# The first two expert blocks start inside the last two attention units

### What does this kernel compute?

```python
x = x + attention(layernorm(x), ctx, mask)            # softmax(QK'/sqrt(128)) V, masked
xf = rms_norm(layernorm(x)); w = softmax(top2(xf @ w_router.T))
up = xf @ w_up[expert].T                               # 128 -> 512, for each token and choice
h = up[:, :256] * silu(up[:, 256:])
out = x + sum_of_2(w * (h @ w_down[expert].T))         # 256 -> 128
```

### What does the change do?

The first blocks' owners are loaded, and blocks 0 and 1 turned, between the value products of unit 30. Step 0 comes ahead of the last slot, which is written out anew for each engine and holds step 1's parts. The low up weights are the last of the three up products and are waited for there. On VectorE the normalisation of unit 31 moves behind block 4's split.

```diff
-            for m in range(NB + 3):
+            step(0)
+            last_slot()
+            late(1)
+            for m in range(2, NB + 3):
                 step(m)
-                if m == 0:
-                    slot(PAIRS - 1, 3)
                 late(m)
...
 ScalarE, even_slot:
                     prep_xt(*((i, 1) if k == 0 else (i + 1, 0)))
+                if u == UNITS - 2:
+                    split_up_weights(i)
                 if is_unit(u):
                     copy_probs_t(u, 0)
                     copy_probs_t(u, 1)
...
-                if k == 2 and is_unit(u):
+                if k == 2 and is_unit(u + 2):
                     split_up_weights(i)
+                if u == UNITS - 2:
+                    block_xt(0)
                 if is_unit(u + 1):
                     exp_unit(i, k + 1)
...
 ScalarE, before_steps and last_slot:
-                for m in range(AHEAD):
+                for m in range(1, AHEAD):
                     block_xt(m)
+            def last_slot():
+                u = UNITS - 1
+                norm_unit(u - 2)
+                copy_turned_row(u - 2)
+                copy_probs_t(u, 0)
+                add_skip(u - 2)
+                copy_probs_t(u, 1)
+                block_xt(1 + AHEAD)
+                block_tanh(1)
+                copy_probs_t(u, 2)
+                copy_o(u)
+                second_gate(u - 2)
...
 VectorE, even_slot:
                     last_probs_t(i, k)
+                if u == UNITS - 2:
+                    split_block(0)
+                    split_up_weights(i)
                 if is_unit(u - 2):
                     best(i, k - 2)
...
-                if u == UNITS - 2:
-                    split_up_weights(i)
...
 VectorE, step, before_steps, last_slot and late (post_sum(i, 3) to gates_second(i, 1) are last_post):
                 if is_block(m + AHEAD):
                     split_block(m + AHEAD)
+                if m == 2:
+                    last_post()
                 if is_block(m):
-                    dve.wait_ge(s_th, m + 1)
...
+                    block_hidden(m)
...
-                for m in range(AHEAD):
+                for m in range(1, AHEAD):
                     split_block(m)
+            def last_slot():
+                i = PAIRS - 1
+                post_sum(i, 2)
+                post(i, 2)
+                gates_sum(i, 0)
+                ln2_stats(i, 2)
+                gates_hot(i, 0)
+                ln2_moments(i, 2)
+                gates_first(i, 0)
+                ln2_var(i, 2)
+                gates_second(i, 0)
+                split_block(1 + AHEAD)
+                block_hidden(1)
+                best(i, 1)
+                best_index(i, 1)
+                last_probs_t(i, 3)
+                best_difference(i, 1)
+                best_number(i, 1)
+                find_places(B - 3)
...
-                if m == 1:
-                    post_sum(i, 3)
...
-                    gates_second(i, 1)
...
 TensorE, even_slot:
                     times_ctx(i, k, 0)
+                if u == UNITS - 2:
+                    pe.wait_ge(s_owner, 1)
+                    load_owners(0)
+                if is_unit(u):
                     times_ctx(i, k, 1)
                 if is_unit(u - 2):
                     route(i, k - 2)
+                if u == UNITS - 2:
+                    first_blocks()
                 if is_unit(u):
                     times_ctx(i, k, 2)
                     times_ctx(i, k, 3)
...
 TensorE, block_up (out of step), first_blocks and last_slot:
-                    products = ((xt_high, wup_high), (xt_high, wup_low), (xt_low, wup_high))
+                products = ((xt_high, wup_high), (xt_low, wup_high), (xt_high, wup_low))
                 for n, (rows, weights) in enumerate(products):
+                    if m == 0 and n == 2:
+                        pe.wait_ge(s_wup_low, E)
...
-            def before_steps():
+            def first_blocks():
                 pe.wait_ge(s_wdn, 16 * E)
-                pe.wait_ge(s_wup_low, E)
+                pe.wait_ge(s_wup_high, E)
                 pe.wait_ge(s_max, UNITS)
-                pe.wait_ge(s_owner, 1)
-                load_owners(0)
                 for m in range(AHEAD):
                     turn_block(m)
+            def before_steps():
+                pass
+            def last_slot():
+                i = PAIRS - 1
+                attend(UNITS - 2)
+                turn(i, 3, 0)
+                turn_row(UNITS - 3)
+                turn(i, 3, 1)
+                turn_block(1 + AHEAD)
+                block_up(1)
+                turn(i, 3, 2)
+                route(i, 1)
+                times_ctx(i, 3, 0)
+                turn(i, 3, 3)
+                times_ctx(i, 3, 1)
+                times_ctx(i, 3, 2)
+                rank_batch(B - 3)
+                times_ctx(i, 3, 3)
```

More of the change, by code:

```diff
@@ L369, in is_block, with run @@
             return not isinstance(m, int) or 0 <= m < NB
-        def run(eng, slot, before_steps, step, late):
+        def run(slot, before_steps, step, last_slot, late):
             for u in range(UNITS - 1):
@@ L820, in block_xt, with block_tanh @@
                 act.activation(xt_high[:, m % (AHEAD + 1)], ps[:, rows_bank(m), 0:P], ACT.Copy).then_inc(s_xt_high, 1)
+            def block_tanh(m):
+                act.wait_ge(s_up, m + 1)
+                wait(act, s_sg, m - 1)
+                act.activation(th[:, m % 2], ps[:, 2 + m % 2, H:H2], ACT.Tanh, scale=0.5).then_inc(s_th, 1)
             def before_steps():
-                for m in range(AHEAD):
+                for m in range(1, AHEAD):
                     block_xt(m)
+            def last_slot():
[10 more added lines that the diff above has]
+                second_gate(u - 2)
             def step(m):
@@ L829, in step @@
                 if is_block(m):
-                    act.wait_ge(s_up, m + 1)
-                    wait(act, s_sg, m - 1)
-                    act.activation(th[:, m % 2], ps[:, 2 + m % 2, H:H2], ACT.Tanh, scale=0.5).then_inc(s_th, 1)
+                    block_tanh(m)
                 if is_block(m - 2):
@@ L864, in late @@
                     second_gate(UNITS - 1)
-            run(act, slot, before_steps, step, late)
+            run(slot, before_steps, step, last_slot, late)
             for n in range(FIRST_CHUNKS):
@@ L1337, in add_base, with block_hidden, last_post @@
                                   ALU.add).then_inc(s_final, 1)
+            def block_hidden(m):
+                dve.wait_ge(s_th, m + 1)
+                dve.scalar_tensor_tensor(sg[:, m % 2], th[:, m % 2], 1.0, ps[:, 2 + m % 2, H:H2], ALU.add,
+                                         ALU.mult).then_inc(s_sg, 1)
+                dve.wait_ge(s_sg, m + 1)
+                wait(dve, s_ht, m - 1)
+                dve.scalar_tensor_tensor(hid[:, m % 2], sg[:, m % 2], 0.5, ps[:, 2 + m % 2, 0:H], ALU.mult,
+                                         ALU.mult).then_inc(s_h, 1)
+            def last_post():
+                i = PAIRS - 1
+                post_sum(i, 3)
+                post(i, 3)
+                gates_sum(i, 1)
+                ln2_stats(i, 3)
+                gates_hot(i, 1)
+                ln2_moments(i, 3)
+                gates_first(i, 1)
+                ln2_var(i, 3)
+                gates_second(i, 1)
             def step(m):
@@ L1385, in late @@
                     find_places(B - 2)
-            run(dve, slot, before_steps, step, late)
+            run(slot, before_steps, step, last_slot, late)
             for n in range(2 * len(CHUNKS)):
@@ L1608, in expert, with block_up @@
                 return pe.snap(owner_regs[m % (2 * CH)], min_val=0, max_val=E - 1)
+            def block_up(m):
+                e = expert(m)
+                pe.wait_ge(s_xt_low, m + 1)
+                wait(pe, s_h, m - 1)
+                products = ((xt_high, wup_high), (xt_low, wup_high), (xt_high, wup_low))
+                for n, (rows, weights) in enumerate(products):
+                    if m == 0 and n == 2:
+                        pe.wait_ge(s_wup_low, E)
+                    last = pe.matmul(ps[:, 2 + m % 2], rows[:, m % (AHEAD + 1)],
+                                     weights[:, bass.ds(e, 1)].rearrange("p a h -> p (a h)"), start=n == 0,
+                                     stop=n == len(products) - 1)
+                last.then_inc(s_up, 1)
+                if m % CH == CH - 1 and is_block(m + 1):
+                    load_owners(m + 1)
             def step(m):
@@ L1616, in step @@
                 if is_block(m):
-                    e = expert(m)
-                    pe.wait_ge(s_xt_low, m + 1)
-                    wait(pe, s_h, m - 1)
-                    products = ((xt_high, wup_high), (xt_high, wup_low), (xt_low, wup_high))
[L1622 to L1629, removed]
+                    block_up(m)
                 if is_block(m - 2):
@@ L1678, in late @@
                     rank_batch(B - 2)
-            run(pe, slot, before_steps, step, late)
```

(1 more changed line is left out.)

### What did one profiled run look like?

One profiled execution on the slowest core, in us unless ns is written; L12 is line 12 of the kernel. 1 busy time (PEld: TensorE's weight loads), 2 busy tenths in 40 slices (PEclk: granted clock), 3 DMA queues, 4 the chain that ended last, 5 costly groups with the idle time before them and its releaser, 6 DMA issues.

```text
span 398.0 us, 10027 instructions
## 1 busy us (share of the span) xinstructions
PE 368.8 (93%) x2634; PEld 341.5 (86%) x2634; DVE 319.5 (80%) x1354; ACT 272.1 (68%) x646; POOL 221.0 (56%) x377
## 2 busy tenths in 40 slices
PE   6599999999999999999999999779999999999940
PEld 6499999999999999999999999768877788888830
DVE  3858889889899898898898899766777777777684
ACT  3247867867867877877877766656676677787730
POOL 6103213565575575476476565437777776666660
PEclk9689999999999999999999999998999999999985
DMA  6894484484584674664763751311333443333767
GB/s 212 248 323 121 147 292 132 156 285 136 198 269 134 216 246 143 231 228 142 249 215 141 262 163 42 89 30 53 82 84 100 115 109 98 92 82 94 265 252 225
DMA packets 57846, 66.65 MB, mean 167 GB/s; under 512 B 5920, under 2 KB 49200, under 8 KB 57792
## 3 DMA queue, kind: packets, MB, share of 16 engines
q1 hardware_dynamic: 51520, 55.15, 44.6%
q0 software_dynamic: 4320, 8.92, 6.6%
q10 hardware_dynamic: 1952, 1.94, 1.4%
HBM read 53.88 MB, written 12.11 MB: 166 GB/s over the span
## 4 chain that ended last, share of the span: by engine, by line
PE 86%; DVE 5%; issue 3%; DMA 2%; POOL 1%; ACT 1%; DVEq 0%; ACTq 0%; POOLq 0%; SPq 0%
PE ps L1468 24%; PE ps L1433 18%; PE ps L1623 13%; PE ps L1450 11%; PE ps L1651 7%; PE ps L1640 3%; PE ps L1596 2%; PE ps L1419 2%; PE ps L1495 2%; DVE base_all L1336 1%; DMA attention<-parts 1%; DVE attention L1330 1%; PE ps L1488 1%; PE ps L1478 1%; PE ps L1413 1%
## 5 line engine op out<-in xcount | busy, mean ns | idle before, releaser
L1468 PE MATMUL ps<-attention,ctx_sb 128*128 128x128 f32 (+1 forms) x832 | 107.6, 278 | 0.0
L1468 PEld LDWEIGHTS ps<-attention,ctx_sb 128*128 128x128 f32 (+1 forms) x832 | 99.0, 192 | 0.0
L654 POOL DMA_INDIRECT parts<-mbias,blk_x x71 | 70.0, 986 | 30.4 <-ACT mbias L847 20.4
L581 POOL DMA_INDIRECT rows_in<-kept,place x64 | 72.5, 1134 | 17.6 <-issue 17.6
L726 ACT ACTIVATE attention<-ps 128x512 f32<-128x512 f32 x96 | 55.5, 597 | 19.8 <-PE ps L1450 19.8
L1450 PE MATMUL ps<-ident,attention 128*128 128x128 f32 (+1 forms) x416 | 64.0, 276 | 0.4 <-ACT attention L726 0.4
L548 POOL TENSOR_TENSOR rstd<-ve,minus_half 128x2 f32<-128x2 f32 x32 | 22.9, 715 | 74.8 <-DVE ve L1009 74.8
L948 DVE CUSTOM_DVE_ANT_0 attention<-ps,mbias 128x1608 f32<-128x1608 f32 x32 | 58.5, 1828 | 7.3 <-issue 6.4
L711 ACT ACTIVATE attention<-attention,ebias 128x1601 f32<-128x1601 f32 x32 | 52.3, 1635 | 8.7 <-DVE ebias L966 8.6
L1433 PE MATMUL ps<-ctxt_high,gt_high 128*128 128x402 f32 x128 | 50.5, 394 | 5.4 <-DVE smax L948 3.4
L1450 PEld LDWEIGHTS ps<-ident,attention 128*128 128x128 f32 (+1 forms) x416 | 51.1, 142 | 3.8 <-ACT attention L726 0.7
(11 more groups left out here) (164 smaller groups left out, 779.4 us busy)
## 6 DMA issues: line engine op xcount, KB each, us to landing
ctxt_in<-ctx_cols SPq DMA_DIRECT2D x16, 800.5 KB
ctx_sb<-ctx_rows SPq DMA_DIRECT2D x16, 768.0 KB
mbias<-mbias_dram SPq DMA_DIRECT2D x15, 800.5 KB, 5.4
blk_x<-rows_in SPq DMA_DIRECT2D x71, 65.0 KB, 1.9
attention<-parts SPq DMA_DIRECT2D x6, 512.0 KB, 5.8
x_in<-x SPq DMA_DIRECT2D x16, 128.0 KB, 2.1
wup_in<-w_up_t SPq DMA_DIRECT2D x8, 256.0 KB, 4.9
out<-base_all ACTq DMA_DIRECT2D x6, 256.0 KB, 2.4
```

The lines of the kernel that those rows point to most:

```text
L581: pool.indirect_dma_start(rows_in, bass.IndirectOffsetOnAxis(ap=place[:, c, u:u + 1], axis=0), kept[:, u % KEPT, c], None).then_inc(s_scat ...
L654: pool.indirect_dma_start(parts, bass.IndirectOffsetOnAxis(ap=blk_x[:, m % XR, D:D + 1].bitcast(I32), axis=0), blk_y[:, m % YR], None).the ...
L1468: last = pe.matmul(ps_o[:, 0:P], ctx_sb[0:n, j, t], probs_t[0:n, t * P:(t + 1) * P], start=t == 0, stop=t == KT - 1)
```

### How fast was the old version?

| | us |
|---|---|
| median of 3 runs | 399.37 (398.77 to 400.51) |
| span of the profiled execution | 398.0 |
| its own time as a run | not listed apart from the three |
| TensorE matmul busy | 368.8 (93%) |
| VectorE busy | 319.5 (80%) |
| ScalarE busy | 272.1 (68%) |
| GpSimd busy | 221.0 (56%) |

### What was predicted before the run?

TensorE was taken to bound the kernel, standing still twice as the block stage starts. Gains of 1.6, 0.7 and 1.0 us summed to 3.3 us, from 399.4 to 396.1 us, range 394.2 to 398.7.

### What happened to the run time?

Change in run time: -0.81%.

The kernel takes 396.05 us (394.75 to 398.04, 11 runs) where the kernel before takes 399.37 us (398.26 to 401.42, 11 runs). The ratio is 0.9919 with a 95% interval of 0.9901 to 0.9937: 3.2 us faster, between 2.5 and 4.0. The profiled execution took 396.96 us as a run, with a span of 395.1 us.

A forecast was written before the change was run, and what follows sets the result against it.

The forecast's parts named there:

- The pauses ahead of unit 31: TensorE between unit 30's value products and unit 31's first attention product: most of 2.04 us idle goes, counted as 1.6 us.
- The exponentials of unit 31: On ScalarE, they stand behind a copy of block 0's rows and start about 0.3 us later.
- The late rows: Block 0's rows come late inside unit 30: TensorE stops, unit 31 waits about 1.5 us, 401 us; slower at 0.06.
- The second pause: TensorE's 1.24 us at 268.30, block 4's split queued behind unit 31's normalisation; putting the split first gains 0.7 us.
- The wait for the last attention product: Between the last value product and its attention product, block 1 no longer fills the wait: some 0.5 us cost.
- The clock: Behind the second pause, two 3 us slices at 0.64 and 0.79 lose 1.7 us; staying up at 0.6 gives 1.0 us.
- It should reach the end: The blocks behind are TensorE's too, so the whole 3.3 us should show at the kernel's end: 396.1 us.

### Why was the prediction right, and where its steps missed?

The change made the kernel 3.2 us faster (0.9919, 0.9901 to 0.9937), 396.05 us where 396.1 was predicted. The main cause is the one named first: TensorE no longer stands still ahead of unit 31, since the first two blocks are turned inside unit 30's value products and only the third up product waits for the low up weights. That part alone took the kernel to 397.70 us (ratio 0.9954, 1.8 us faster). All of the change without it stayed at 398.78 us (0.9976, 1.0 us faster). So it carries 1.8 to 2.3 of the 3.2 us. It works in two ways. The pauses themselves go, and the clock no longer falls to half behind the later one: in the profile of the kernel with the turning alone the stretch ahead of unit 31 is 0.94 us shorter, and the held clock gives 1.27 us. Taken out of the change, where the clock stays full either way, the turning costs the 2.3 us, of which the stretch shows 1.57.

- **The pauses ahead of unit 31, priced 1.6 us: right.** From unit 30's first value product to the attention product at the head of slot 31 it took 6.73 us before and takes 5.08 now, 1.65 less. (The prediction calls that product unit 31's; it is unit 30's, which changes nothing in the sum.) With the turning put back behind unit 30, pauses of 1.26 and 0.67 us return and the stretch is 6.65 us. The exponentials of unit 31 start 0.42 us later, where 0.3 was estimated. In the old place, 0.77 us passed between the end of the low weights at 255.13 and the turning at 255.90, with the loading of four owners between them; inside the value products the loading shows no gap.
- **The late rows, the way to a slower kernel: real, but small.** TensorE did wait for the first two blocks' rows inside unit 30, 0.24 + 0.36 us in the change and 1.07 + 0.24 us in the kernel with the turning alone, and under 0.25 us in all in two other kernels with the same order there. With the turning alone unit 31's exponentials did start 1.25 us later than before, near the 1.5 us that the prediction feared, but TensorE reached slot 31 0.94 us earlier all the same, the clock fall behind it did not come, and the kernel was 1.8 us faster than before.
- **The second pause, priced 0.7 us net: the failed step.** From slot 31's head to block 5's turning the profile shows 10.31 us before and 8.51 now, 1.8 us less. The reason given was half of it: that the split waited on VectorE behind unit 31's normalisation. In front of that normalisation stood block 1's gating (0.42 + 0.42 us), which the change takes into slot 31. Either move is nearly enough: with the normalisation put first again the pause is 0.39 us, not 1.24, and the stretch 9.25 us; with the old order of slot 31 it is 8.98 us. With both undone it is 10.31 us. And the sum had only a cost for moving block 1: inside slot 31 its products also fill a pause of 0.42 us ahead of a turning of probabilities, which is there in every profile with the old order of that slot and in none with the new one (the row from before, then from the change, in TensorE's timelines below). The wait for the last attention product, priced 0.5 us, is 0.37.

```profile
260.30 0.66 PE L1450 MATMUL ps<-ident,attention 128*128 128x128 f32 x4 [0.42 <-ACT attention L726]
...
260.08 0.60 PE L1503 MATMUL ps<-ident,attention 128*128 128x128 f32 x4
```

- **The clock, priced 1.7 us at a chance of 0.6: the direction right, the full price high.** The granted clock was 0.64 and 0.79 behind the second pause and is 1.00 now. The kernel with the turning alone has the same 1.24 us pause and the same order behind it, but a full clock: from block 5's turning to its up product it takes 3.78 us against 5.05, so the fall cost 1.27 us. The change keeps 1.05 of them, as 0.31 us of waiting stand in that stretch. The Trainium skill (TensorE: Matmul & The Clock Gate, "Part 1: The HAM clock gate") gives the clock two states, half and full, 1.2 and 2.4 GHz; the trace agrees, with a granted clock of 0.50 and of 1.00 in the kernel before (busy times by window):

```profile
269.10:272.20 3.10, 3.10 (x14) 2.71 (x13) 0.98 (x3) 1.57 (x5) 2.39 (x6) 0.50 0.07 21
272.60:276.00 3.40, 3.38 (x22) 2.67 (x21) 2.46 (x13) 2.85 (x11) 2.29 (x3) 1.00 0.18 58
```

- **"It should reach the end": only in part.** By block 5's first up product the profiles show 22.09 - 17.59 = 4.5 us, more than the 3.3 of the sum, and the runs show 3.2. Of that 0.44 us go back at step 12, where TensorE needs GpSimd's counts of the choices: steps 12 to 13 take 2.23 us in place of 1.79. In all eight profiles GpSimd's last count lies 16.4 to 16.7 us behind its first operation on unit 31 (`rstd`), which waits for VectorE's normalisation of unit 31, and the change moves that normalisation back. So, counted from unit 30's first value product, the count starts only 2.24 us earlier than before, while TensorE reaches step 12 4.48 us earlier. With the normalisation put first again the count starts 3.35 us earlier, and the steps take 1.80 us. That later place thus gains 0.53 us between slot 31's head and block 5's first up product (13.04 - 12.51) and gives 0.44 back here, and the times show no gain for it that is clear of noise (396.75 against 396.05 us; with the old order of slot 31, 397.70 against 397.74).
- **What is left of the way to the end isn't settled.** From unit 30's first value product to the end of the program the profile of the change takes 142.67 us and that of before 146.75 (147.81 in its second), 4.1 us or more apart, so the rest, some 0.9 us, isn't lost behind step 12. Two readings are open. One is chance: between the first up products of blocks 5 and 70 two executions of the very same kernel before took 105.61 and 106.66 us, the change 106.18. The other is the start: the three profiles with the old order on TensorE reach unit 30's first value product at 251.26 to 251.63 us, the five others at 251.77 to 252.71. One profile of each can't tell them apart. The meeting of 396.1 and 396.05 is thus in part luck: the second pause was worth 1.1 us more than its price, and some 1.3 us on the way were not counted.

GpSimd's first operation on unit 31, its last count and the product that needs it, in the timeline of the change:

```profile
267.08 0.72 POOL L549 TENSOR_TENSOR rstd<-ve,minus_half 128x2 f32<-128x2 f32 x1 [3.10 <-DVE ve L1031]
...
283.53 0.48 POOL L564 TENSOR_TENSOR seen<-seen,both 128x8 fp32r<-128x8 f32 x2
...
284.06 0.28 PE L1643 MATMUL ps<-both,before_r 128*128 128x16 f32 x1
```

in that of the kernel before, where the count lay there for 2 us:

```profile
267.91 0.72 POOL L548 TENSOR_TENSOR rstd<-ve,minus_half 128x2 f32<-128x2 f32 x1 [3.47 <-DVE ve L1009]
...
284.57 0.48 POOL L563 TENSOR_TENSOR seen<-seen,both 128x8 fp32r<-128x8 f32 x2
...
287.10 0.26 PE L1584 MATMUL ps<-both,before_r 128*128 128x16 f32 x1
```

and in that of the change with the normalisation put first again, where it lay there for 1 us:

```profile
265.26 0.72 POOL L549 TENSOR_TENSOR rstd<-ve,minus_half 128x2 f32<-128x2 f32 x1 [2.35 <-DVE ve L1031]
...
281.73 0.48 POOL L564 TENSOR_TENSOR seen<-seen,both 128x8 fp32r<-128x8 f32 x2
...
283.19 0.26 PE L1643 MATMUL ps<-both,before_r 128*128 128x16 f32 x1
```

### What carries over to other kernels?

Where one stage hands over to the next, put the first preparations of the new stage inside the last dense work of the old one, and let each product wait only for the operand that it needs: here that gave 1.8 us by itself, of which a clock that no longer fell to half was more than half by its profile. When a wait names one instruction, look at the whole queue ahead of it: the 1.24 us pause was filled by two things, and moving either away ended most of it, so the gains of the two moves don't add. A gain in one stretch must be followed to the next meeting of the engines: the normalisation that moved out of the way of one wait was what GpSimd's count hung on, 16 us later, and 0.44 us went back there.

### What did the runs show of the hardware?

The clock fell to half behind the second pause in both profiles of the kernel before, where TensorE had stood idle 1.36, 0.68 and 1.24 us (1.27, 0.67 and 1.08 in the second) between the end of unit 30's value products and block 5's turning. It stayed at full with the first two pauses alone (1.26 and 0.67 us), and with the last alone (1.24 us, beside 1.07 and 0.24 us of waiting for rows). So in these traces neither group of pauses brought it down by itself, only both; what in them decides is not shown.

The time for the same instructions differs between executions by as much as the effects that one would like to read: the blocks 5 to 70 of one kernel by 1.05 us at a full clock, and the way to the first value product by 0.44 us between two profiles of the kernel before and by 1.28 us between that kernel and the change. Stretches that are counted from a common instruction, and timed ratios beside them, settled most of what spans could not.
